# Attention block: value-output projection applied to the tokens before the softmax mix, in place of after it

### What is the reference?

```python
qkv = x @ w_qkv + b_qkv                   # (16, 512, 384)
q, k, v = split(qkv, 3)
attn = softmax(q @ k^T / sqrt(128))       # (512, 512) for each sequence
o = attn @ v
x = layernorm(x + o @ w_proj + b_proj)
```

```python
a = layer_norm(x) * nw + nb
combine, dispatch = top1_gate(a, wg, capacity)
moe = combine * expert_mlp(dispatch * a)
x = layernorm(x + mlp(a) * coef0 + moe * coef1 + x)
```

### What does the change do?

The tokens are multiplied by `w_vp` first (`values_in`, four matmuls of 128 columns, from the transposed input), one step ahead. ScalarE copies the result from PSUM bank 4 to `y_v` (`yv_copy`, in the place of `o_copy`). The mix then uses the softmax weights as the stationary operand and `y_v` as the moving one: 16 matmuls of 128 columns, whose result has tokens on partitions and is what the layer norm reads. `out_proj` and `o_copy` are gone. On TensorE's list of a step the four projecting matmuls move from behind the rank matmuls to right behind the scores. Bank 4 is shared with the transposes of the softmax weights, so these wait for the copy.

```diff
                     def load_xt(b, u):
                         wait(sp, xtL_ready, b - 1)
+                        wait(sp, yv_done, b - 1)
                         sp.dma_start(xt_in[:, u], x_T[:, bass.ds(b * T, T)]).then_inc(xt_loaded[u], 16)
                     def load_x(b, u):
                         wait(sp, xb_ready, b - 1)
-                        wait(sp, pv_done, b - 1)
...
                     def values(b, u, blocks):
                         if blocks[0] == 0:
-                            pe.wait_ge(x_loaded[u], (b // 2 + 1) * 16)
+                            pe.wait_ge(yv_ready, b + 1)
                             pe.wait_ge(probT_ready, J * (b + 1))
                             wait(pe, r1_ready, J * b)
-                        for k in blocks:
-                            mm = pe.matmul(psum[6][:], x_in[:, u, k], probT[:, u, k], start=(k == 0), stop=(k == J - 1))
+                        for j in blocks:
+                            for k in range(J):
+                                mm = pe.matmul(psum[6][:, j * D:(j + 1) * D], probT[:, u, k, j * P:(j + 1) * P],
+                                               y_v[:, u, k], start=(k == 0), stop=(k == J - 1))
                         if blocks[-1] == J - 1:
                             mm.then_inc(pv_done, 1)
...
                             wait(pe, probT_ready, J * b + j - 1)
+                            if j == 0:
+                                pe.wait_ge(yv_ready, min(b + 2, NB))
...
-                    def out_proj(b, u):
-                        pe.wait_ge(oT_ready, b + 1)
-                        for j in range(J):
-                            mm = pe.matmul(psum[6][:, j * D:(j + 1) * D], oT[:, j * P:(j + 1) * P], w_vp[:],
+                    def values_in(b, u):
+                        pe.wait_ge(xt_loaded[u], (b // 2 + 1) * 16)
+                        wait(pe, yv_ready, b)
+                        wait(pe, probT_ready, J * (b - 2) + 3)
+                        for j in range(J):
+                            mm = pe.matmul(psum[4][:, j * D:(j + 1) * D], xt_in[:, u, j * P:(j + 1) * P], w_vp[:],
                                            start=True, stop=True)
-                        mm.then_inc(proj_done, 1)
+                        mm.then_inc(yv_done, 1)
...
+                    values_in(0, 0)
...
                         if real(i):
                             scores(i, u)
+                        if real(i + 1):
+                            values_in(i + 1, v)
                         if real(i - 1):
                             values(i - 1, v, range(J - 1))
...
-                        if real(i - 1):
-                            out_proj(i - 1, v)
...
-                    def o_copy(b, u):
-                        act.wait_ge(pv_done, b + 1)
-                        wait(act, proj_done, b)
-                        act.activation(oT[:], psum[6][:], ACT.Copy).then_inc(oT_ready, 1)
+                    def yv_copy(b, u):
+                        act.wait_ge(yv_done, b + 1)
+                        wait(act, pv_done, b - 1)
+                        act.activation(y_v[:, u].rearrange("p j d -> p (j d)"), psum[4][:], ACT.Copy)\
+                            .then_inc(yv_ready, 1)
...
+                    yv_copy(0, 0)
...
-                        if real(i - 1):
-                            o_copy(i - 1, v)
                         if real(i + 1):
+                            yv_copy(i + 1, v)
                             z_high(i + 1, v)
...
                         ve.wait_ge(rinv_ready, b + 1)
-                        ve.wait_ge(proj_done, b + 1)
+                        ve.wait_ge(pv_done, b + 1)
                         ve.wait_ge(xb_ready, b + 1)
```

More of the change, by code:

```diff
@@ L232, in build @@
             probT = sb1("probT", [P, 2, J, T])
-            oT = sb1("oT", [P, T])
+            y_v = sb1("y_v", [P, 2, J, D])
             r1 = sb1("r1", [P, 2, J, D])
@@ L277, in build @@
             pv_done = sem1("pv_done")
-            oT_ready = sem1("oT_ready")
-            proj_done = sem1("proj_done")
+            yv_done = sem1("yv_done")
+            yv_ready = sem1("yv_ready")
             rinv_ready = sem1("rinv_ready")
```

### Where does the old version spend its time?

One profiled execution on the slowest core, in us unless ns is written; L12 is line 12 of the kernel. 1 busy time (PEld: TensorE's weight loads), 2 busy tenths in 40 slices (PEclk: granted clock), 3 DMA queues, 4 the chain that ended last, 5 costly groups with the idle time before them and its releaser, 6 DMA issues. The chain is left out here.

```text
span 469.2 us, 8248 instructions
## 1 busy us (share of the span) xinstructions
PE 408.4 (87%) x2362; PEld 325.8 (69%) x2362; DVE 349.6 (75%) x1205; ACT 304.3 (65%) x614; POOL 240.7 (51%) x249
## 2 busy tenths in 40 slices
PE   4799999999989999987589999999978589999940
PEld 3567767776666666657468888888767479999940
DVE  4666888888888887753179999999813578888785
ACT  2568777777777777774377777877754456666530
POOL 3225777777777877775300000000007788888851
PEclk9999999999999999998979999999999989999985
DMA  5653333333232222111432333341111123433431
GB/s 172 246 189 127 113 113 113 112 106 101 100 96 92 76 74 67 60 51 42 150 113 91 118 96 120 117 134 68 45 47 51 55 75 85 85 75 74 88 93 45
DMA packets 26564, 45.45 MB, mean 97 GB/s; under 512 B 4197, under 2 KB 9443, under 8 KB 26520
## 3 DMA queue, kind: packets, MB, share of 16 engines
q1 hardware_dynamic: 21606, 38.28, 24.1%
q0 software_dynamic: 4096, 6.21, 6.7%
q10 hardware_dynamic: 818, 0.44, 0.3%
HBM read 21.94 MB, written 16.78 MB: 83 GB/s over the span
## 5 line engine op out<-in xcount | busy, mean ns | idle before, releaser
L1179 POOL DMA_INDIRECT moe<-moe_dram,slot_all x64 | 69.4, 1084 | 138.4 <-DMA moe_dram<-e_out 120.5
L175 PEld LDWEIGHTS bank<-res_out,h 128*128 128x128 f32 x512 | 69.8, 201 | 9.7 <-ACT h L161 4.9
L175 PE MATMUL bank<-res_out,h 128*128 128x128 f32 x512 | 71.3, 286 | 3.5 <-ACT h L161 3.1
L201 POOL DMA_INDIRECT slots_dram<-xn_both,slot_i x64 | 64.0, 1001 | 19.7 <-issue 19.7
L391 PE MATMUL bank<-probT,x_in 128*128 128x512 f32 x128 | 61.0, 601 | 0.8 <-issue 0.8
L521 ACT ACTIVATE prob<-bank,nmax 128x512 f32<-128x512 f32 x64 | 43.7, 686 | 27.6 <-DVE nmax L627 27.5
L985 ACT ACTIVATE h<-bank,vecs 128x512 f32<-128x512 f32 x64 | 44.1, 689 | 15.3 <-PE bank L936 13.1
L161 ACT ACTIVATE h<-bank,vecs 128x512 f32<-128x512 f32 x64 | 40.7, 678 | 11.8 <-PE bank L156 11.8
L627 DVE TENSOR_REDUCE nmax<-bank 128x1 f32<-128x512 f32 x64 | 42.6, 686 | 4.5 <-PE bank L382 4.0
L1069 DVE TENSOR_TENSOR hL<-h,hH 128x512 fp32r<-128x512 f32 x64 | 44.3, 693 | 2.2
L552 ACT ACTIVATE probT<-bank 128x512 f32<-128x512 f32 x64 | 34.8, 596 | 16.7 <-PE bank L432 16.7
(11 more groups left out here) (150 smaller groups left out, 1034.8 us busy)
## 6 DMA issues: line engine op xcount, KB each, us to landing
kept<-xn_both SPq DMA_DIRECT2D x16, 512.0 KB, 3.3
xt_in<-x_T SPq DMA_DIRECT2D x16, 256.0 KB, 3.6
x_in<-x_tok SPq DMA_DIRECT2D x16, 256.0 KB, 2.6
slots_dram<-zero_t SPq DMA_DIRECT2D x4, 1024.0 KB
s_in<-slots_dram SPq DMA_DIRECT2D x16, 256.0 KB, 2.8
moe_dram<-e_out SPq DMA_DIRECT2D x16, 256.0 KB, 2.0
out<-res SPq DMA_DIRECT2D x16, 256.0 KB, 2.9
wi_in<-inter_w SPq DMA_DIRECT2D x8, 256.0 KB, 3.5
```

Of the source, the lines that this page charges most:

```text
L175: mm = pe.matmul(R, h2[:, u, c, j * P:(j + 1) * P], res_out[:, c], start=False, stop=(c == IC - 1), skip_group_check=True)
L201: po.indirect_dma_start(out=slots_dram, out_offset=bass.IndirectOffsetOnAxis(ap=slot_i[:, u, j:j + 1], axis=0), in_=xn[:, u, j], in_offset ...
L1179: po.indirect_dma_start(out=moe[:, k, j], out_offset=None, in_=moe_dram, in_offset=bass.IndirectOffsetOnAxis(ap=slot_all[:, b, j:j + 1], a ...
```

### How fast was the old version?

| | us |
|---|---|
| median of 3 runs | 472.16 (472.15 to 472.75) |
| profiled execution, its own time | 471.06 |
| profiled span | 469.2 |
| TensorE matmuls busy | 408.4 (87%) |
| VectorE busy | 349.6 (75%) |
| ScalarE busy | 304.3 (65%) |
| GpSimd busy | 240.7 (51%) |

### What happened to the run time?

Change in run time: +0.91%.

The change made the kernel slower: 476.28 us (474.50 to 478.82, 6 runs) against 472.15 us (471.06 to 472.75, 6 runs), a ratio of 1.0091 with a 95% interval of 1.0058 to 1.0124. The forecast of 471.6 us, 470.0 to 474.0, missed.

A forecast was written before the change was run, and what follows sets the result against it. The prediction took a GpSimd, VectorE and ScalarE loop to bound the 12.57 us attention step, with TensorE savings mostly becoming waiting. About 0.6 us gained in the first and last steps gave 471.6 us, range 470.0 to 474.0.

The forecast's parts named there:

- The step is a loop over GpSimd, VectorE and ScalarE, and the changed matmuls are not in it: Attention stage, 12.57 us a step: GpSimd factors, VectorE maxima, ScalarE exponentials and rounding, scatters, factors again; no changed matmul inside.
- The amount on TensorE stays, some 0.3 us less a step: TensorE per step: mixing about 3.25 us instead of about 3.6, projection some 0.8 before and after; nearly all saved becomes waiting.
- The wait ahead of the ranks: TensorE waiting for VectorE's mask before the rank matmuls, 0.83 us a step on average; predicted to stay about as it is.
- In the first three and the last few steps some tenths each reach the end, 0.6 us gained: Steps where the scatter or low part is missing: less TensorE work shortens the run, about 0.6 us together.
- The end of the first stage: Last few attention steps, lacking the scatter or low part: some tenths each saved, within the 0.6 us total.
- The rival named in the prediction: Weight transposes behind bank 4's copy, or start-up work, delay scores 0.2 us a step, 3 us over 16; chance slower 0.23.

### Why was the prediction wrong?

**The main cause.** The change costs 3.4 to 4.1 us (475.71 against 472.33, and 476.28 against 472.15), and in the traces most of it is lost while the pipeline starts. The third sequence's factors on GpSimd, an operation that marks how far the pipeline is, come at 59.64 us in place of 56.07. From there on, ten steady steps lose 1.10 us, and the last steps give 0.37 back.

The steady steps lose time to a tie that has nothing to do with the changed matmuls: VectorE's slot numbers start together with a GpSimd operation, and in some steps GpSimd's holds VectorE's, which makes a step of 12.6 us in place of 12.1. With this tie taken out of both kernels by one reordering on VectorE, all steady steps were 12.1 us. The third sequence's factors came at 57.66 us in the kernel before and at 60.80 in the changed one, 3.14 us later, and the two profiled executions differed by 3.43 us. By the medians the change then cost 1.8 us (473.61 against 471.80), about half, and the intervals of the two overlap. So that the start costs most of the time is what the traces show; how large its share is in the median is not settled.

The tie costs time in 28 of 50 steady steps of the five traces of changed order that have it, and in 5 of 20 of the two of the old order; at 0.47 us each, that is 3.1 steps or 1.5 us more in ten. That these shares differ by the change, and not by the few traces, is likely and not shown. Why the new order should lose the tie more often stays open, since both starts lie too close for the trace to say which came first.

A third part of the time varies within one kernel: from the last sequence's factors to the end, two traces of the same changed kernel took 258.8 and 255.8 us. In the first of them the granted clock was 0.86 from 212 to 220 us, in the second 1.00, and the last gate logits came 1.5 us sooner behind the factors.

**"The step is a loop over GpSimd, VectorE and ScalarE, and the changed matmuls are not in it": right in the steady state.** A step is 12.1 us before and after wherever the slot numbers are not held. In the long steps the scatters wait for VectorE's slot numbers, which the loop as it was predicted left out. The 12.57 us that the prediction gave for a step came from the one long step in ten of that trace.

**"The amount on TensorE stays, some 0.3 us less a step": mis-sized.** From 60 to 180 us TensorE is busy 112.3 us before and 114.4 after, over ten steps: 0.2 us more a step. In step 1 the 16 new matmuls lasted 3.74 us and the four old ones 3.59, where about 3.25 and 3.6 were expected. The wait ahead of the ranks, which was to stay or grow, fell from 8.3 to 4.2 us in ten steps. It cost nothing in the steady state, where TensorE still waits for the mask.

**"In the first three and the last few steps some tenths each reach the end, 0.6 us gained": this step failed.** It took the start as a matter of TensorE's total work. What counts there is what stands in front of what:

- In step 0 the first scores end sooner and leave TensorE idle for 2.88 us behind the projection of the second sequence, since the row maxima wait for VectorE's preparations. Behind the idle time the granted clock was 0.61 from 20 to 24 us, where it was 1.00 in the kernel before, and 16 transposes took 3.66 us. With three matmuls put into the gap the clock was 1.00 and the first sequence's factors came at 34.56 in place of 35.71 us. By the Trainium skill, TensorE: Matmul & The Clock Gate, "What's actually happening", the throttled clock is the default and activity releases it; this pair of traces agrees, with 0.61 behind the gap and 1.00 with the gap filled. The filling did not always do it: in the three other traces with the gap filled the clock was 0.57 to 0.68 from 20 to 24 us. Without the tie the filling took 2.06 us off the median (473.61 to 471.55) and so brought it level with the kernel before without the tie (471.80). But in the traces its factors of the third sequence came only 0.90 us sooner, still 2.24 us behind that kernel, and 3.2 of the 4.1 us by which its span was shorter lay behind the last sequence's factors, where the filling adds nothing. With the tie it took off nothing that shows (476.43), and one trace of the old order had the low clock there as well.
- In step 1 there are no ranks to wait for, so the projection's 0.88 us come straight ahead of the mix, the next z and the layer norm; the loss grew from 1.72 to 2.76 us within that step. In step 3 VectorE waited 0.85 us for the ranks in place of 0.35, and an operation of VectorE ahead of the mask, held until one of GpSimd's ended, took 1.26 us in place of 0.78.
- The transposes of step 0 waited 1.39 us for the copy out of their bank.

Leaving the projections of three sequences out, in the kernel with filled gap and no tie, brought the third sequence's factors from 59.90 to 58.73 us; moving them behind the mix and the matmuls of the next z did not help (477.16 us), and the transposes then waited 0.78 us for the copy. How the loss at the start divides between gap, place, copy and held operations isn't settled: the medians of these kernels differ by less than their executions scatter.

**The end of the first stage: right in kind, small.** Without the old output matmuls in it, the last step was 9.70 us from factors to factors in place of 10.44, and the step ahead of it 11.84 in place of 11.47, so 0.37 us were gained.

**The rival named in the prediction** (the wait for bank 4 or the start-up work push the scores back by 0.2 us in each of 16 steps, 475 us) had the sign and, within 1.3 us, the time; that the time came so near is luck. Its mechanism was half right: start-up work and the copy did push the scores back, by 1.72 us in step 0, but not in every step.

### What carries over to other kernels?

A wait that hides new work in the steady state of a software pipeline is not there in its first steps: walk through steps 0 to 3 one by one when work moves within an engine's list, and ask there what stands in front of the chain and whether an earlier finish only makes an idle gap. Where two engines start within some hundredths of a microsecond of each other and one then holds the other, remove that tie before comparing variants; here one reordered operation did it, and the kernel before itself went from 473.33 to 471.80 us. And compare marks within the traces as well as medians: two executions of one kernel differed here by 3 us behind the last sequence's factors.

### What was not expected of the hardware?

A VectorE operation on four columns took 1.30 us in place of 0.17 in some steps: it ended only when a GpSimd operation of 1.28 us, which had started with it, was through. The Trainium skill, SBUF — State Buffer, "SBUF: two separate sides", has such a rule: GpSimd and certain VectorE operations hold a shared pair of ports exclusively, whichever starts first keeps it for the whole instruction, and the other blocks. The traces agree for VectorE: in the 40 steady steps of the four kernels without the tie, the slot numbers, up to 0.03 us ahead of GpSimd's operation, took 0.17 us, and the coefficients, 0.05 to 0.08 us behind it, 1.25 to 1.27. That GpSimd is blocked in its turn, no run here shows: its operation took 1.28 to 1.32 us in either order. What the starts decided, too close for the trace to tell apart, moved whole steps by 0.47 us.
